# Row maxima split before they are transposed, and 40 unread products behind the opening of an attention kernel

### What is the reference?

```python
xn = layernorm(x)                                   # x: [2, 1024, 128] f32
out = x + attn_ref(xn) + ffn_ref(xn)

def ffn_ref(x):                                     # 16 heads of 8, batch 2
    q = svd_moe(x, qWm, qU, qS, qV, qb, top2, gates) * SCALE
    k = svd_moe(x, kWm, ...)
    v = svd_moe(x, vWm, ...)
    p = softmax(einsum('bhsd,bhtd->bhst', q, k))    # [2, 16, 1024, 1024]
    ctx = einsum('bhst,bhtd->bhsd', p, v)
    return svd_moe(ctx, oWm, ...)

def attn_ref(x):                                    # per batch and channel
    h = layernorm(x) * ln1_g + ln1_b
    k, v, r = mix(h) @ w_tk, mix(h) @ w_tv, sigmoid(mix(h) @ w_tr)
    x = x + r * wkv(time_decay, time_first, k, v)   # a scan over 1024 tokens
    h2 = layernorm(x) * ln2_g + ln2_b
    return x + sigmoid(mix(h2) @ w_cr) * (square(relu(mix(h2) @ w_ck)) @ w_cv)
```

### What was edited?

The maxima are no longer negated on reduction. GpSimd splits them into three bf16 parts while they still lie as 128x16 (queries on partitions), each part in columns 16 to 31 of a zeroed 32-column operand. Three products with the negated identity transpose and negate them into rows 16 to 31, 48 to 63 and 80 to 95 of the bank of the values (`PV_BANK`), where the values only add zeros. ScalarE copies 96 rows out, and three transfers a pair (before: six) place them. So no place of the A ring is a transposition any more. The three products stand behind the values of step 5 of each pair, and the values of the next step wait until it has been copied. The opening has 46 A scores (before: 48 and one transposition); three more mixes are in the opening, and the values of the second batch move from it into steps 10 and 15. Behind the opening stand 40 products of 128 columns into bank 0, which nobody reads. The last product of a quarter's RWKV numerator on GpSimd, and its sum, move from t = 18 of the quarter to t = 19.

```diff
-LEAD = 17
-LEAD_UNITS = 8
-TURN_PLACE = 4
-SPLIT_STEP = 4
-A_PLACES = 33
+LEAD_UNITS = 7
+A_PLACES = 2 * UNITS
+OPENING = A_PLACES + 2 * LEAD_UNITS
+OPENING_TURN = 36
+TURN_STEP = 5
...
-FILL_JOBS.update({26: [("late", 0)], 28: [("late", 1)], 30: [("late", 2)], 31: [("late", 3)],
-                  38: [("values", 2)], 41: [("values", 3)]})
-LATE_MIXED = {2: 6, 3: 7, 9: 8, 10: 9, 15: 10, 16: 11}
-LATE_GATES = {12: 2, 18: 3}
+FILL_JOBS.update({26: [("late", 0)], 28: [("late", 1)], 30: [("late", 2)], 31: [("late", 3)]})
+FILL_JOBS.update({38: [("mixed", 6)], 40: [("mixed", 7)], 42: [("mixed", 8)]})
+LATE_JOBS = {2: ("mixed", 9), 3: ("mixed", 10), 9: ("mixed", 11), 10: ("values", 2), 15: ("values", 3)}
+LATE_GATES = {2: 2, 12: 3}
...
-            def place_max(p, s, heads=(0, 1)):
-
-                sp.wait_ge(max_parts_ready, p + 1)
-                for i in range(PARTS):
-                    for e in heads:
-                        sp.dma_start(q_tail[HALF * e + MAX_ROW + i:HALF * e + MAX_ROW + i + 1, s % 2, :],
-                                     max_parts[KEY_TILES * e:KEY_TILES * (e + 1), s % 2, i, :]
-                                     ).then_inc(max_in[s % 2], 16)
+            def place_max(p, s, some=range(PARTS)):
+
+                sp.wait_ge(turn_read, p + 1)
+                for i in some:
+                    sp.dma_start(q_tail[MAX_ROW + i:MAX_ROW + i + HALF + 1:HALF, s % 2, :],
+                                 max_rows[32 * i + 16:32 * i + 32, s % 2, :]).then_inc(max_in[s % 2], 16)
...
             def split_max(p, s):
-                rows_, res_ = max_rows[:, s % 2, :], max_res[:, s % 2, :]
-                m0, m1, m2 = (max_parts[:, s % 2, i, :] for i in range(PARTS))
-                pool.wait_ge(turn_read, p + 1)
+
+                left = max_left[:, s % 2, :]
+                m0, m1, m2 = (max_op[:, s % 2, i, 16:32] for i in range(PARTS))
+                pool.wait_ge(half_combined, p + 1)
                 if p >= 2:
-                    pool.wait_ge(b_ready, (p - 1) * 16 + 1)
-                g.tensor_tensor(m0, rows_, zero_rows[:, :], ALU.add).then_inc(max_part, 1)
+                    pool.wait_ge(turn_ps, p - 1)
+                g.tensor_copy(m0, left).then_inc(max_part, 1)
...
+            def copy_turned(p):
+
+                act.wait_ge(turn_ps, p + 1)
+                if p >= 2:
+                    act.wait_ge(max_in[p % 2], 16 * PARTS * (p // 2))
+                a.copy(max_rows[:, p % 2, :], banks[0:32 * PARTS, PV_BANK, 0:P]).then_inc(turn_read, 1)
...
-                if k == TURN_PLACE:
-                    pe.wait_ge(half_combined, n)
-                    nc.tensor.transpose(dst[0:2 * KEY_TILES, 0:P], neg_max[:, (n + 1) % 2, :],
-                                        ident[:, :]).then_inc(a_ready, 1)
-                    return
...
+            def turn_max(p):
+
+                pe.wait_ge(max_part, p * 4 + 4)
+                for i in range(PARTS):
+                    last = mm(banks[32 * i:32 * i + 32, PV_BANK, 0:P], max_op[:, p % 2, i, :], neg_ident[:, :],
+                              start=(p == 0), stop=True, skip_group_check=True)
+                last.then_inc(turn_ps, 1)
...
             for at in range(OPENING):
                 fill_place(at)
                 between(at)
-            pe.wait_ge(kvr_read, 6)
+            pe.wait_ge(kvr_read, 9)
             pe.wait_ge(late_read, CHUNKS)
-            pe.wait_ge(v_read, CHUNKS)
+            pe.wait_ge(v_read, 2)
+            warm(40, 0)
...
+                if step == TURN_STEP + 1 and p + 1 < PAIRS:
+                    pe.wait_ge(turn_read, p + 2)
                 if step > 0:
                     values(p, s, step - 1)
                 elif p > 0:
                     values(p - 1, (p - 1) % SETS, KEY_TILES - 1)
+                if step == TURN_STEP and p + 1 < PAIRS:
+                    turn_max(p + 1)
```

More of the change, by code:

```diff
@@ L33 @@
 FILL_JOBS.update({15 + 2 * m: [("mixed", m)] for m in range(6)})
-FILL_JOBS.update({26: [("late", 0)], 28: [("late", 1)], 30: [("late", 2)], 31: [("late", 3)],
-                  38: [("values", 2)], 41: [("values", 3)]})
-LATE_MIXED = {2: 6, 3: 7, 9: 8, 10: 9, 15: 10, 16: 11}
-LATE_GATES = {12: 2, 18: 3}
+FILL_JOBS.update({26: [("late", 0)], 28: [("late", 1)], 30: [("late", 2)], 31: [("late", 3)]})
+FILL_JOBS.update({38: [("mixed", 6)], 40: [("mixed", 7)], 42: [("mixed", 8)]})
+LATE_JOBS = {2: ("mixed", 9), 3: ("mixed", 10), 9: ("mixed", 11), 10: ("values", 2), 15: ("values", 3)}
+LATE_GATES = {2: 2, 12: 3}
 LATE_SPLITS = {2: 0, 5: 1, 8: 2, 10: 3}
-LATE_VALUES = {7: 2, 9: 3}
+LATE_VALUES = {11: 2, 16: 3}
 SETS = 4
@@ L128, in build @@
         probs = sb("probs", [P, 4, 2, CHUNK])
[L130 to L135, removed]
+        half_max = sb("half_max", [P, 2, KEY_TILES * 2 * 2])
+        max_left = sb("max_left", [P, 2, KEY_TILES * 2])
+        max_op = sb("max_op", [P, 2, PARTS, 32], BF16)
+        max_rows = sb("max_rows", [32 * PARTS, 2, P], BF16)
         ctx_sb = sb("ctx_sb", [P, 2, CHUNK])
@@ L163, in build @@
         h2_carried = sem("h2_carried")
-        max_parts_ready = sem("max_parts_ready")
         ctx_copied = sem("ctx_copied")
@@ L247, in build @@
         half_combined = sem("half_combined")
+        turn_ps = sem("turn_ps")
         attn_ready = sem("attn_ready")
@@ L326, in build @@
         fill_order = ["h0", "h1", "h2", "h3", "v0", "v1"] + [f"kvr{m}" for m in range(6)]
-        fill_order += [f"late{j}" for j in range(CHUNKS)] + ["v2", "v3"]
+        fill_order += [f"late{j}" for j in range(CHUNKS)] + [f"kvr{m}" for m in range(6, 9)]
         def fill_bank(name):
@@ L343, in flat, with place_of @@
             return t[:, :, :].rearrange("p b t -> p (b t)")
[L345 to L356, removed]
+        def place_of(u):
             return u % 2, u // 4, u // 2 % 2
-        def exists(n, k):
-            return 1 <= n <= PAIRS if k == TURN_PLACE else n < PAIRS
         def jobs_at(step):
             here = [(name, q) for q in range(QUARTERS) for name, t in PRODUCT_STEP.items() if q * GAP + t == step]
-            return here + ([("mixed", LATE_MIXED[step])] if step in LATE_MIXED else [])
+            return here + ([LATE_JOBS[step]] if step in LATE_JOBS else [])
         ring, step_ring = [], []
[L369 to L372, removed]
+        ring += [("place", *divmod(at, A_PLACES)) for at in range(OPENING)]
         for step in range(STEPS):
@@ L378, in build @@
                 at = len(ring)
-                ring += [("place", n, k) for k in unit_places(unit) if exists(n, k)]
-                if unit == TURN_PLACE // 2 - 1 and exists(n, TURN_PLACE):
-                    ring.append(("place", n, TURN_PLACE))
+                if n < PAIRS:
+                    ring += [("place", n, 2 * unit), ("place", n, 2 * unit + 1)]
                 groups.append(range(at, len(ring)))
@@ L388, in ring_bank @@
             return bank(A_BANK + at % 3)
-        def is_turn(at):
-            return ring[at][0] == "place" and ring[at][2] == TURN_PLACE
         def filled(at):
             return sum(kind == "place" for kind, _, _ in ring[:at + 1])
-        def turned(at):
-            return sum(is_turn(i) for i in range(at + 1))
         def released(at):
             kind, name, q = ring[at]
-            if is_turn(at):
-                return turn_read, turned(at)
             if kind == "place":
-                return a_read, filled(at) - turned(at)
+                return a_read, filled(at)
             taken_by = {"mean": (centred2, q + 1), "var": (log_var_q, q + 1), "cr": (cr_step, 2 * q + 1),
-                        "cv": (gated, q + 1), "mixed": (kvr_read, q + 1)}
+                        "cv": (gated, q + 1), "mixed": (kvr_read, q + 1), "values": (v_read, q + 1)}
             return taken_by[name] if name in taken_by else (relu_ready, q * 4 + int(name[2:]) + 1)
@@ L485, in _ @@
             stage_v(0, 0)
-            place_max(0, 0, heads=(0,))
+            place_max(0, 0, range(2))
             def one_step(p, step):
@@ L553, in _ @@
             g.memset(zero_c[:, :], 0.0)
-            g.memset(zero_rows[:, :], 0.0).then_inc(zeros_ok, 1)
+            g.memset(max_op[:, :, :, :], 0.0).then_inc(zeros_ok, 1)
             g.memset(hT[:, :, 0:1], 0.0)
@@ L621, in split_max @@
             def split_max(p, s):
-                rows_, res_ = max_rows[:, s % 2, :], max_res[:, s % 2, :]
-                m0, m1, m2 = (max_parts[:, s % 2, i, :] for i in range(PARTS))
-                pool.wait_ge(turn_read, p + 1)
+                left = max_left[:, s % 2, :]
+                m0, m1, m2 = (max_op[:, s % 2, i, 16:32] for i in range(PARTS))
+                pool.wait_ge(half_combined, p + 1)
                 if p >= 2:
-                    pool.wait_ge(b_ready, (p - 1) * 16 + 1)
-                g.tensor_tensor(m0, rows_, zero_rows[:, :], ALU.add).then_inc(max_part, 1)
[L628 to L633, removed]
+                    pool.wait_ge(turn_ps, p - 1)
```

(81 more changed lines are left out.)

### What does the profiler show before the change?

One profiled execution on the slowest core, in us unless ns is written; L12 is line 12 of the kernel. 1 busy time (PEld: TensorE's weight loads), 2 busy tenths in 40 slices (PEclk: granted clock), 3 DMA queues, 4 the chain that ended last, 5 costly groups with the idle time before them and its releaser, 6 DMA issues.

```text
span 460.4 us, 8465 instructions
## 1 busy us (share of the span) xinstructions
PE 430.5 (93%) x3192; PEld 142.5 (31%) x3192; DVE 369.1 (80%) x649; ACT 345.6 (75%) x469; POOL 207.4 (45%) x270
## 2 busy tenths in 40 slices
PE   1989979999999999998999999999999999999993
PEld 1744232222232223222323222222322222322152
DVE  8468897999999997798999789999978988960023
ACT  3447735878987798777688868878986977898762
POOL 5039580874471635482453457426364620523200
PEclk9998997999999999999999999999999999999998
DMA  7004303050515151403232322433332313010314
GB/s 234 9 8 55 40 5 32 7 72 10 70 16 72 15 68 18 62 8 54 29 59 25 60 24 30 53 50 32 52 32 24 57 18 47 1 36 7 111 47 158
DMA packets 46332, 20.82 MB, mean 45 GB/s; under 512 B 37460, under 2 KB 37588, under 8 KB 46292
## 3 DMA queue, kind: packets, MB, share of 16 engines
q1 hardware_dynamic: 45424, 19.60, 26.8%
q10 hardware_dynamic: 868, 0.69, 0.5%
HBM read 4.88 MB, written 5.24 MB: 22 GB/s over the span
## 4 chain that ended last, share of the span: by engine, by line
PE 73%; DVE 20%; ACT 3%; DMA 2%; issue 1%; SPq 0%; DVEq 0%
PE banks L1429 23%; PE banks L1418 17%; DVE neg_half L1164 16%; PE banks L1356 14%; PE banks L1388 8%; PE banks L1313 3%; ACT probs L977 2%; PE banks L1208 1%; DMA parts<-ctx_dram 1%; PE banks L1319 1%; PE banks L1347 1%; DVE run L1130 1%; PE banks L1247 1%; DMA x_sb<-in_x_dram 1%; PE banks L1296 1%
## 5 line engine op out<-in xcount | busy, mean ns | idle before, releaser
L1164 DVE TENSOR_REDUCE neg_half<-banks 128x1 f32<-128x512 f32 x512 | 318.3, 683 | 28.9 <-PE banks L1356 27.8
L977 ACT ACTIVATE probs<-banks 128x1024 f32<-128x1024 f32 x256 | 248.3, 1022 | 60.2 <-PE banks L1418 56.9
L1429 PE MATMUL banks<-probs,v_op 128*32 128x512 f32 x1024 | 137.3, 608 | 0.6 <-ACT probs L977 0.6
L1356 PE MATMUL banks<-k_main,q_main 64*128 64x512 bf16 x512 | 117.5, 388 | 5.4 <-DVE neg_half L1164 3.9
L1418 PE MATMUL banks<-q_main,k_main 64*128 64x512 bf16 x512 | 99.0, 380 | 2.8 <-issue 2.4
L1418 PE MATMUL banks<-q_tail,k_tail 35*128 35x512 bf16 x512 | 99.0, 380 | 0.0
L1356 PEld LDWEIGHTS banks<-k_main,q_main 64*128 64x128 bf16 x512 | 35.7, 93 | 155.3 <-DVE neg_half L1164 133.0
L1418 PEld LDWEIGHTS banks<-q_main,k_main 64*128 64x128 bf16 x512 | 25.8, 96 | 32.2 <-ACT probs L977 13.1
L1418 PEld LDWEIGHTS banks<-q_tail,k_tail 35*128 35x128 bf16 x512 | 25.7, 95 | 27.9 <-issue 1.1
L1429 PEld LDWEIGHTS banks<-probs,v_op 128*32 128x32 f32 x1024 | 20.2, 108 | 32.3 <-issue 28.4
L627 POOL TENSOR_TENSOR max_parts<-max_rows,zero_rows 16x128 bf16<-16x128 f32 x16 | 8.5, 528 | 47.0 <-ACT max_rows L898 47.0
(11 more groups left out here) (177 smaller groups left out, 429.1 us busy)
## 6 DMA issues: line engine op xcount, KB each, us to landing
ctx_dram<-ctx_sb SPq DMA_DIRECT2D x16, 256.0 KB, 2.0
q_main<-parts SPq DMA_DIRECT2D x60, 48.0 KB
k_main<-parts SPq DMA_DIRECT2D x60, 48.0 KB
parts<-ctx_dram SPq DMA_DIRECT2D x8, 256.0 KB, 4.3
mat_sb<-in_mats_dram SPq DMA_DIRECT2D x2, 768.0 KB, 5.3
q_tail<-max_parts SPq DMA_DIRECT2D x93, 2.0 KB
v_op<-V SPq DMA_DIRECT2D x16, 64.0 KB, 3.8
out_dram<-x_sb SPq DMA_DIRECT2D x4, 256.0 KB, 3.1
```

The lines of the kernel that those rows point to most:

```text
L977: a.activation(probs[:, (2 * step + h) % 4, :, :], banks[:, 2 * h:2 * h + 2, :], ACT.Exp).then_inc(b_read, 1)
L1164: v.tensor_reduce(neg_half[:, n % 2, u:u + 1], ring_bank(at), axis=AX.X, op=ALU.max, negate=True).then_inc(a_read, 1)
L1356: mm(dst, q_main[HALF * e:HALF * (e + 1), s, P * c:P * c + P], k_main[HALF * e:HALF * (e + 1), s, CHUNK * h:CHUNK * h + CHUNK], start=True ...
L1429: last = mm(banks[g:g + 32, PV_BANK, :], v_op[:, s % 2, step, e, :], probs[:, (2 * step + h) % 4, e, :], start=(step == 0), stop=(step == ...
```

### How fast was the old version?

| | before |
|---|---|
| median of 3 runs | 464.46 us (462.77 to 466.57) |
| the profiled execution | 462.16 us |
| its span | 460.4 us |
| TensorE products busy | 430.5 us (93%) |
| VectorE busy | 369.1 us (80%) |
| ScalarE busy | 345.6 us (75%) |
| GpSimd busy | 207.4 us (45%) |
| mean granted TensorE clock | 0.985 |

### What happened to the run time?

The kernel now needs 2.8% less time.

| | before | after |
|---|---|---|
| median, same comparison | 463.62 us (461.12 to 466.57, 4 runs) | 450.79 us (450.12 to 451.88, 4 runs) |
| ratio | | 0.9723 (95% interval 0.966 to 0.9786) |
| span of the profiled execution | 460.4 us | 450.1 us |

The kernel is 2.8% faster. In the later comparisons the kernel before took 461.8 us (13 runs) and 462.6 us (7 runs), so the gain is 11 to 13 us; the two traces differ by 10.3 us. One execution of the kernel before with a lower clock (470.18 us) is left out of the last ratios.

The account below looks back on a forecast made before the run. TensorE was taken as the bound, VectorE close behind. Gains of 2.7 + 1.5 + 0.9 + 0.3 + 0.5 = 5.9 us, less about 1 us for new waits, gave 4.9 us, so 459.6 us, range 454.5 to 464.5.

Parts of the forecast that it names:

- new waits for the maxima: Steps: the maxima now arrive later, so about 1 us was taken off the forecast gain.
- the turn of the maxima: Each of 15 pairs: three narrow bf16 products replace the transposition; 2.7 us of TensorE time and 1.5 us of lost lead gained.
- What bounds the kernel: From first B scores to last values: TensorE bounds, 2.49 us a bare step; VectorE follows closely with four row maxima.
- strongest case for a slower kernel: Next pair's first B scores lack their maxima: 0.8 us in 15 pairs, clock falling too, 471 us; over 1% slower 0.09.
- TensorE's own time: Each of 15 pairs: 0.28 us transposition against an estimated 0.1 us for three products, 15 x 0.18 = 2.7 us gained.
- the bank that the transposition held: One of three A banks, held until ScalarE had read it: 0.1 us a pair for lost lead, 1.5 us gained.
- The clock: Behind the opening: its fall was put at 2.7 us; if the 40 products prevent it, 0.5 us is gained.
- the 40 unread products: Behind the opening: they cost 2.2 us of TensorE and are to prevent the fall of the clock.
- The opening: Two A scores fewer where VectorE sets the pace at 0.6 us each, 0.15 us each later on TensorE: 0.9 us gained.
- one job less in the steps: Steps: one job of weights fewer there, about 0.3 us gained.

### Why was the prediction right in direction and wrong in size?

The forecast was 459.6 us (range 454.5 to 464.5), a gain of 4.9 us; measured were 450.79 us, a gain of about 12 us, of which the two traces show 10.3 us. Two steps of the forecast failed: it took off 1 us for new waits for the maxima where 2.8 us of old waits went, and it put the turn of the maxima at 4.2 us where it was worth 6.2 us.

**Main cause of the gain.** The transposition of a pair's maxima left the ring of three PSUM banks through which the A scores go. In the traces this is 6.2 us of the 10.3: the step that held it became 0.52 us shorter in a typical pair, and the next one, which holds the three products now, 0.08 us longer. With the turn alone put back into the ring the kernel took 457.05 us instead of 450.79 us, and its steps grew by 6.3 us.

**What bounds the kernel** was right. The forecast took TensorE as the bound of the steps with VectorE close behind. Five extra products of 0.23 us beside the turn made the step 0.20 to 0.23 us longer in each of 15 pairs.

**The waits for the maxima had the wrong sign,** and this is the larger miss, 3.8 us. The forecast took off 1 us for them, since the turn now comes a step later, and its strongest case for a slower kernel was a wait of 0.8 us in every pair. (With the clock falling all the same its own terms add that case up to 473 us, 464.46 - 5.4 + 2.2 + 12, and not to 471.) In the trace after, TensorE waits ahead of no pair's first B scores. Instead the kernel before had two such waits, ahead of pairs 6 and 13, of 1.87 us in the larger case, and they went: 2.8 us. With nothing but three transfers a pair instead of six the kernel before took 459.64 us against 461.8 us, and the same two steps became 2.04 and 0.74 us shorter. Six issues took SyncE 4.00 us, three take 1.68 us. The stretch of the chain from which the forecast reasoned, 135 to 165 us, has no such wait; a look at every pair's first B scores would have found the two others. The Trainium skill ("DMA: Bandwidth & Descriptors", Rules for kernel authors) advises to issue a transfer early and to wait for it late, so that its fixed cost is hidden; the trace agrees: TensorE went on 1.1 us after the last of the six issues had ended, and where three issues ended 1.6 us ahead of the B scores it did not wait.

**The turn was sized too small,** by 2.0 us. The forecast gave 0.18 us a pair for TensorE's own time (0.28 us of transposition against about 0.1 us of narrow products) and allowed 0.1 us for the bank that the transposition held, 4.2 us in all. Measured is 0.52 - 0.08 = 0.44 us in a typical pair. The own time was about right: 0.28 us went and 0.08 us came. The term that was too small is the ring's. By subtraction it is 0.44 - 0.20 = 0.24 us a pair; with the narrow products put in the ring 0.42 - 0.08 = 0.34 us came back, but there they also stand in the chain with 0.24 us, where they have 0.05 us behind the values. So 0.24 to 0.34 us a pair hang on the ring, where 0.1 us was allowed. The reason stands in the chain: an entry of the ring may be filled only when the entry three before it has been read, here by VectorE, so with one more entry TensorE waits for a further read of 0.6 us before it may go on to the values. The view of the transposition's line in the kernel before had it (idle time before it and its weight load, in us, and how often, by what ended it):

```profile
its engine sat idle before it (us, times) until:
  DVE neg_half L1164: 10.7, 30
```

The two idle times overlap, so 10.7 us is not the price, but 30 waits in front of 16 transpositions and their 16 weight loads say that the entry waits for VectorE in nearly every pair. The forecast counted the duration and guessed the wait.

**The clock** in the first steps was sized right and put down to the wrong thing. The forecast gave its fall 2.7 us, and the two first steps became 2.65 us shorter; the first values took 1.06 us instead of 1.93 us. But the 40 unread products have no part in it: without them the granted clock is 1.00 in the same steps, no step is longer, and the steps begin 1.40 us earlier. Their cost was forecast as 2.2 us; 1.4 us of it reached the start of the steps. Moving the mixes and the values back where they had been did not bring the fall back either. The two traces with the old, longer opening (the kernel before, and the same with three transfers) have a fall in the first steps, and the six with the shorter one have none; which part of the shorter opening does it was not run, and stays open. Each trace is one execution, and over 13 executions of the kernel before the mean granted clock went from 0.974 to 0.985, so the 2.65 us are those of the one that was traced. The Trainium skill ("TensorE: Matmul & The Clock Gate", What's actually happening) says that the clock follows how busy TensorE has recently been, and that where a ramp lies varies from run to run. The first is in keeping with the stretches here but not isolated by any run; with the second the traces agree: with the same work of TensorE in the opening, the clock fell in it in one trace (0.66 from 60 to 65 us) and not in another (1.00).

**The opening** was forecast to end 0.9 us earlier for two A scores fewer, and it ended 1.1 us later. The traces take the sum apart, from the start of the opening's seventh row maximum to the first exponentiation (us):

| kernel | clock falls in this stretch | its length |
|---|---|---|
| before | no | 29.5 |
| before, with three transfers a pair | yes | 31.5 |
| after | yes | 31.1 |
| after, without the 40 products | yes | 29.55 |
| after, late jobs as before | no | 29.15 |
| after, late jobs as before, without the 40 products | no | 27.7 |

The shorter opening alone is worth 29.5 - 27.7 = 1.8 us, twice the forecast, as the transposition is out of it too. The 40 products take 1.5 us of this back, counted in this stretch. The rest, 29.55 - 27.7 = 1.9 us, is the three mixes in place of two values together with the fall of the clock, which came with them: in the kernel after, two of the three mixes took 1.80 us each at the low clock, and the third 1.13 us. How much is the fall and how much the mixes was not separated, but a fall there is not free: the second row of the table has the same work of TensorE as the first and is 2.0 us longer. The 0.3 us forecast for one job less in the steps is nothing: with the old jobs the steps' sum is the same within 0.05 us.

Together: forecast 4.2 (turn) + 1.7 (opening, jobs and clock less the 40 products) - 1 (new waits) = 4.9 us. By the traces: 6.2 + (2.65 - 1.1) + 2.8 - 0.3 = 10.3 us. The parts between turn and waits so came to nearly what was forecast, 1.55 us against 1.7 us, but not from the terms that it named.

### What carries over to other kernels?

An operation in a short ring of buffers costs what its entry makes the producer wait, and not only its duration: ask which read releases its slot, and move it to another bank if one has rows to spare. Look at the wait for an input that comes once a round in every round of the loop, as a wait that shows in 2 rounds of 16 was worth 2.8 us here, and half as many transfer issues removed it. Try products that are to keep the clock up by leaving them out alone, since the same change may have mended the clock in another way.

### What did the hardware show that was not expected?

- Identical code came out nearly identical over 127 steps: without the 40 products no step of the trace differed by over 0.03 us from the kernel after. Step by step subtraction of two traces so resolves 0.1 us, where medians of four runs differed by 0.6 us with overlapping ranges. This holds for differences only: with the turn back in the ring the opening's first row maximum started at 31.54 us and in the kernel after at 32.82 us, with the same code up to there, so the times from the start of the kernel carry 1.3 us that no change made.
- 40 unread products that kept TensorE busy for 2.41 us let the steps begin only 1.40 us later than in a kernel without them: the rest fell into time in which TensorE waited for reads of its banks anyway (without the products it is idle for 0.48 us ahead of its A score at 65.78 us, until VectorE has read).
- The granted clock fell once more inside the opening in some of these kernels (at 0.68 on average from 60 to 65 us without the 40 products) and not in others (1.00 with the old jobs and without the 40 products). Such a fall was not free there either: with the same work of TensorE, the opening's last row maximum started 1.3 us later behind a fall, at 67.7 instead of 66.4 us. In the first steps, where TensorE is the bound, the longer fall of the kernel before cost 2.65 us.
